# Order of three groups of TensorE instructions in the table stages of a graph network

### Which function is being tuned?

```python
def _edge_conv(x, src, dst, W1, b1, W2, b2, n_nodes):
    xi = x[dst]
    xj = x[src]
    m = jnp.concatenate([xi, xj - xi], axis=-1)
    h = jax.nn.relu(m @ W1 + b1) @ W2 + b2
    agg = jax.ops.segment_max(h, dst, num_segments=n_nodes)
    return jnp.where(jnp.isfinite(agg), agg, 0.0)
```

### What does the change do?

In `products`, the gathered table's product now comes first, then the next chunk's transposes, then the own table's product. The waits on `s_bf` and `s_af` move with their products, and so do the increments of `s_tb` and `s_ta`. All three layers call this function.

```diff
                 cc = l * NC + 2 * i + s
                 pe.wait_ge(s_xs, cc + 1)
-                pe.wait_ge(s_af, cc + 1)
-                for b in range(CB):
-                    last = mm(flat[:, b * P:(b + 1) * P], xs[s][:, b * P:(b + 1) * P], wd[:, l], start=True, stop=True)
-                last.then_inc(s_ta, 1)
-                if turn:
-                    turn_x(*turn)
                 pe.wait_ge(s_bf, cc + 1)
                 for b in range(CB):
                     last = mm(flat[:, 1024 + b * P:1024 + (b + 1) * P], xs[s][:, b * P:(b + 1) * P], w1[:, l, 1],
                               start=True, stop=True)
                 last.then_inc(s_tb, 1)
+                if turn:
+                    turn_x(*turn)
+                pe.wait_ge(s_af, cc + 1)
+                for b in range(CB):
+                    last = mm(flat[:, b * P:(b + 1) * P], xs[s][:, b * P:(b + 1) * P], wd[:, l], start=True, stop=True)
+                last.then_inc(s_ta, 1)
```

### What does the profiler show before the change?

The page is one execution under the profiler, slowest core; times in us unless marked ns, Lnnn a source line. Parts: engine busy times, 40 slices in busy tenths (PEclk is TensorE's granted clock), DMA queues, the critical chain, the costliest instruction groups (busy, mean ns, idle before and its releaser), DMA issues.

```text
span 9264.7 us, 183189 instructions
## 1 busy us (share of the span) xinstructions
PE 6624.3 (72%) x41106; PEld 5180.1 (56%) x41106; DVE 5390.0 (58%) x10027; ACT 5839.1 (63%) x16681; POOL 6701.8 (72%) x7038
## 2 busy tenths in 40 slices
PE   6777787776677777777667777777777555555555
PEld 5666666665566666666556666666643333333333
DVE  4777777775588677778456555555565333333334
ACT  3666666664466666666446666666656777777776
POOL 4777777776777777777677777777765777777775
PEclk8999999998899999999889999999998777777777
DMA  6555555664455555665445555566555111111112
GB/s 148 161 163 160 162 163 158 157 164 124 124 157 161 160 160 163 157 157 163 137 139 159 156 163 164 168 159 156 162 195 186 54 54 54 54 54 54 54 54 67
DMA packets 897435, 1252.05 MB, mean 135 GB/s; under 512 B 187691, under 2 KB 604715, under 8 KB 896381
## 3 DMA queue, kind: packets, MB, share of 16 engines
q1 hardware_dynamic: 656660, 785.18, 27.0%
q0 software_dynamic: 224992, 461.63, 21.3%
q10 hardware_dynamic: 15408, 0.88, 0.1%
HBM read 824.72 MB, written 424.03 MB: 135 GB/s over the span
## 4 chain that ended last, share of the span: by engine, by line
POOL 39%; issue 24%; DMA 17%; PE 7%; ACT 5%; ACTq 4%; POOLq 2%; DVE 1%; SPq 0%; DVEq 0%
POOL agg L918 27%; DMA agg<-tab_b,idx_all 14%; POOL work L975 9%; PE ps L1285 4%; ACT agg L1402 3%; DMA work<-z_tab,work 2%; POOL work L890 2%; POOLq L911 2%; ACTq L1387 2%; ACTq L1402 1%; PE ps L1261 1%; PE ps L1262 1%; ACT tab_a L1502 0%; DVE tab_a L2284 0%; ACT agg L1334 0%
## 5 line engine op out<-in xcount | busy, mean ns | idle before, releaser
L918 POOL DMA_INDIRECT agg<-tab_b,idx_all x4992 | 4765.2, 955 | 1647.8 <-issue 1134.9
L1036 PE MATMUL ps<-tab_a 128*128 128x128 f32 x20544 | 3021.3, 281 | 5.5 <-issue 5.5
L1036 PEld LDWEIGHTS ps<-tab_a 128*128 128x128 f32 x20544 | 2819.6, 199 | 5.8 <-issue 5.8
L1402 ACT ACTIVATE agg<-agg 128x128 f32 x5136 | 1165.8, 297 | 2304.4 <-POOLq L904 2215.1
L1034 PE MATMUL ps<-ident,agg 128*128 128x128 f32 x5136 | 1462.0, 285 | 1448.6 <-ACT agg L1402 1349.2
L1765 DVE TENSOR_TENSOR_SCAN agg<-agg,ps 128x512 f32<-128x512 bf16 x1284 | 1638.8, 1276 | 982.5 <-PE ps L1043 978.6
L975 POOL DMA_INDIRECT work<-z_tab,work x1708 | 1611.6, 944 | 575.9 <-issue 455.9
L1285 PE MATMUL ps<-tab_a,work 128*128 128x256 f32 x3416 | 1224.5, 521 | 918.9 <-DMA work<-z_tab,work 639.6
L1391 ACT ACTIVATE tab_a<-tab_a 128x256 f32 x5136 | 1702.5, 404 | 20.0 <-issue 11.1
L1034 PEld LDWEIGHTS ps<-ident,agg 128*128 128x128 f32 x5136 | 744.3, 145 | 1685.6 <-issue 1526.3
L1285 PEld LDWEIGHTS ps<-tab_a,work 128*128 128x128 f32 x3416 | 838.0, 257 | 1305.8 <-DVE tab_a L2284 1114.2
(11 more groups left out here) (280 smaller groups left out, 3244.3 us busy)
## 6 DMA issues: line engine op xcount, KB each, us to landing
agg<-row_two SPq DMA_DIRECT2D x1284, 256.0 KB
scan_rows<-agg SPq DMA_DIRECT2D x1284, 256.0 KB
agg<-tab_b,idx_all POOLq DMA_INDIRECT x4992
z_tab<-tab_a SPq DMA_DIRECT2D x84, 512.0 KB, 3.4
work<-z_tab,work POOLq DMA_INDIRECT x1708, 2.5
tab_b<-work SPq DMA_DIRECT2D x42, 448.0 KB, 3.1
work<-in_x SPq DMA_DIRECT2D x26, 448.0 KB, 5.3
z_tab<-work SPq DMA_DIRECT2D x14, 512.0 KB, 3.8
```

The source lines that it names most:

```text
L918: g.indirect_dma_start(ring[:, to:to + P], None, tab_b, bass.IndirectOffsetOnAxis(ap=idx_all[:, c:c + 1], axis=0)).then_inc(s_rows[G % HG] ...
L1036: last = mm(to, tabs[at.s][:, t, h * P:(h + 1) * P], hot_t[at.s][:, h, t * P:(t + 1) * P], start=False, stop=(h == 1))
L1402: last = a_(rows[s][:, t, :], ring[:, bass.ds(slot[t], P)], ACT.Copy)
```

### What were the times without the change?

| | before |
|---|---|
| median of 3 runs | 9258.53 us (9257.77 to 9259.05) |
| profiled execution, its own time | 9266.54 us |
| its span in the profile | 9264.7 us |
| TensorE matmul (PE) busy | 6624.3 us, 72% |
| TensorE weight load (PEld) busy | 5180.1 us, 56% |
| VectorE (DVE) busy | 5390.0 us, 58% |
| ScalarE (ACT) busy | 5839.1 us, 63% |
| GpSimd (POOL) busy | 6701.8 us, 72% |
| mean granted TensorE clock | 0.914 of full speed |

### Faster or slower?

New time over old: 1.0028, so close to no change.

| | before | after |
|---|---|---|
| median of 8 runs each | 9258.79 us | 9281.92 us |
| lowest to highest | 9251.64 to 9270.88 us | 9276.1 to 9299.6 us |
| profiled execution, its own time | 9266.54 us | 9277.66 us |

The ratio is 1.0028, 95% interval 1.0018 to 1.0039: the kernel became slower by 23.1 us in the medians, above the range that was given (9256 to 9276 us). The two profiled executions lie nearer to each other than the medians: their spans differ by 11.1 us only. What lies outside the table stages of layers two and three took 8994.1 us in the one and 8982.9 us in the other, and between 8982.9 and 9011.2 us in all the traces of this document, though the change does not touch most of it. So what follows reads the two stages, not the spans.

The account below looks back on a forecast made before the run. GpSimd's gathers were taken to pace the table stages of layers two and three. Last chunks 1.6, gathered lateness 1.5 and layer one 2 made about 5 us on 9258.5: 9263.5 us, range 9256 to 9276 us, same 0.90.

Parts of the forecast that it names:

- What bounds the stage: Table stages of layers two and three: GpSimd's gathers set the pace, seven making a chunk of about 8.7 us.
- The term that was mis-sized: Layers two and three, slow clock: ring a little longer than 8.7 us, so lateness may gather; 1 to 2 us allowed.
- Its rival for a slower time: TensorE stays on low clock, ring about 10.5 us, 13 chunks 1.8 us late each, twice: about 9305 us; slower 0.08.
- GpSimd's lead: Table stages: GpSimd waits for the transposes alone, which come several us before it wants the buffer.
- The last chunk: End of layers two and three's stages: guard and 1.73 us gathered product later, eviction about 0.8 us later, twice.
- Layer one: Gathered product waits for ScalarE's eviction, some 0.6 us over about six chunks, 3.6 us; shorter tail gives back about 1.6.

### Why was the prediction wrong?

**Main cause.** The change closed a ring in the table stages of layers two and three: gathered product, the next chunk's transposes, own product, bias addition, the next chunk's guard, and the next gathered product. On TensorE's low clock it takes 10.1 us (from 4616.04 to 4626.16 in the trace), where GpSimd's gathers take 8.75 us for a chunk. So each chunk on the low clock fell further behind, and in the traces the two stages became 9.5 and 12.7 us longer, 22.2 us together, where the medians differ by 23.1 us. That these two figures lie so close is in part luck: each stage was read from one trace, and outside the two stages the trace of after was 11.1 us shorter than that of before. With the new order in these two layers alone the median rose by 23.1 us as well; with the new order in layer one alone no loss was measured (ratio 1.0001). With VectorE doing the guard ahead of the bias addition, which takes the own product and the bias out of the ring, no loss was measured either (ratio 1.0001, 0.9992 to 1.0010).

**What bounds the stage.** That GpSimd's gathers set the pace before was right: they hold 65.6% of the chain that ended last in layer three's stage. The prediction took this to hold after the change as well. It didn't: their share fell to 11.9%.

**The term that was mis-sized.** This is the step that failed. The prediction saw the ring, called it "a little longer than 8.7 us" on the slow clock, and allowed 1 to 2 us (1.5 in its sum) for lateness that gathers from chunk to chunk. In the traces the lateness up to the last chunk's transposes was 10.9 us in layer three's stage (8.2 + 2.7) and 8.7 us in layer two's: 19.6 us. Its rival for a slower time had the ring at about 10.5 us on the low clock for 13 chunks, 1.8 us late each. That mechanism is what the trace shows, with smaller sizes: 10.2 us from one chunk to the next, about 1.45 us over GpSimd's 8.75, in the last eight steps of each stage. The prediction gave a slower time a chance of 0.08 and no working for the length of its ring, though its rows held unlike durations of a product side by side (1.73 and 2.68 us for seven blocks).

In the new order the low clock was no exception. Over the two whole stages the granted clock was 0.70 and 0.67 in the trace of after, and 0.71 and 0.74 with the new order in these two layers alone; in two traces of the old order it was 0.77 or 0.78. TensorE works from the gathered product to the own product without a break and then stands idle for about 3.3 us, while VectorE does bias and guard; in the second half of both stages each gathered product ran at 1.2 GHz again (3.35 us for 7 blocks, against 1.83 us at 2.4 GHz). At 2.4 GHz the ring costs nothing: it took 7.5 us where the trace of after has a chunk on that clock (4589.22 to 4596.69), and with 13 unused products in the idle time the clock from 4575 to 4660 us was 1.00 and the time that of before (ratio 1.0001). The more chunks on the low clock, the more was lost: nine slow gathered products in a row came with 12.7 us more in layer three's stage, five (in the trace with the new order in these two layers alone) with 6.8 us.

The Trainium skill, page "TensorE: Matmul & The Clock Gate", section "HAM oscillation — how this bites in real kernels", says that a wait in a loop of matmuls can let the clock drop, so that the next round starts at half rate. The traces here agree (0.70 and 0.81 in two traces with the idle time, 1.00 with it filled, over the same 85 us), and they add that it costs only where TensorE is in the ring that sets the pace: in the old order, filling the idle time raised the clock from 0.80 to 0.92 and changed no time (ratio 1.0001).

**GpSimd's lead.** The prediction held that GpSimd waits for the transposes alone and that these come several us before it wants the buffer. The lead was real and hid nothing in the end: lateness first ate it, then GpSimd waited 4.1 us in layer three's stage (nothing before), and after its last gather TensorE was still behind, so the last transposes began 11.0 us after that issue instead of 2.9 us. A lead of the producer defers lateness to the stage's end; it does not cancel it.

**The last chunk.** The last eviction was forecast to come 0.8 us later in each stage from the order alone. From the last transposes to the last eviction it took 0.8 us more in layer two (9.6 to 10.5 us) and 1.8 us more in layer three (8.6 to 10.4 us); the last gathered product took 3.36 us on the low clock in both, where 1.73 us was put in, but in layer two the old order had a slow product there too (3.36 us for the last own product).

**Layer one.** The wait for ScalarE's eviction ahead of the gathered product is there, up to 0.5 us a chunk and 3.2 us in all, as forecast (0.6 us for about six chunks, 3.6 us). The price for the time was put at 2 us; with the new order in layer one alone the kernel came to 1.0001 of before (0.9992 to 1.0010, about 7 us less to 9 us more). Neither 2 us nor nothing is shown.

**What stays open.** The 8 runs of the kernel after reach from 9276 to 9299.6 us, and only one of them has a profile. That the low clock lasts for more chunks in some of them than in others would fit, and the two traces of the new order in layers two and three do differ in this; but the rest of the program also differs by up to 28 us from trace to trace. What makes the clock settle low at one chunk and not at another is open: in the trace of after a gathered product ran at 2.4 GHz right behind an idle time of 3.31 us (at 4589.22), as long as those ahead of the slow ones.

### What carries over to other kernels?

Before moving a group of instructions on one engine, write down the ring that it closes: which operation of another engine, queued in order there, now waits for the moved group, and what comes back. Compare the ring's length with the pace-setter's period at TensorE's low clock, not at a mean of mixed rows, and multiply the excess by the chunks. Where a reorder is wanted on one engine, the order on the engine that consumes its results has to be changed with it: here a swap of guard and bias on VectorE left no loss that could be measured.

### What did the runs show of the hardware?

The order of the same instructions changed TensorE's granted clock: over layer three's table stage it was 0.77 in two traces of the old order, and 0.67 and 0.74 in two of the new one. With unused products in the idle time it was 1.00 from 4575 to 4660 us. In all four stages of the two traces with the new order, once two gathered products in a row had run at 1.2 GHz, all later ones of the stage did too. Between 4575 and 4660 us the clock of that order was 0.70 in one trace and 0.81 in the other: a mean over a stretch of one trace does not give the clock of an order.

Here a higher clock was worth time only where TensorE was in the ring that sets the pace. Filling the idle time took back the loss of about 23 us in the new order, and changed nothing that could be measured in the old one, where the clock rose from 0.80 to 0.92.
